# Biases off the tensor engine, values projected by head half, and a new step order in a four-layer gated attention and expert kernel

## The diff under test

The output bias, multiplied by its gate at the start, is added to x by POOL in a new step `p_bias` after the normalisation; the logits' bias is added by VectorE as it copies the logits out. Both bias matmuls go. The columns of Wv are sorted by side, and each half of the partitions receives only its own 64 columns, in one bank instead of two; VectorE copies them in four operations instead of eight. The mask of the scores is read as rows of 128 repeated 4 times instead of rows of 64 repeated 8 times. Some 40 times in the table `AT` change. All of one kind, cut:

```diff
-    "p_load": [-0.982] * 4,
+    "p_load": [-0.922, -0.764, -0.93, -0.93],
-    "q_scores": [-0.394] * 4,
-    "scores_each": [0.1, 0.1, 0.069, 0.1],
-    "q_neg": [-0.06, -0.06, -0.06, -0.138],
+    "q_scores": [-0.394, -0.394, -0.394, -0.419],
+    "scores_each": [0.087, 0.1, 0.069, 0.1],
+    "q_neg": [0.0, -0.06, -0.06, -0.163],
-    "f_rstd": [1.24] * 4,
+    "f_rstd": [0.746] * 4,
-    "u_high": [0.12] * 4,
-    "u_two": [0.28] * 4,
+    "u_high": [0.12, 0.12, 0.12, 0.311],
+    "u_two": [0.28, 0.28, 0.28, 0.853],
+    "p_bias": [-0.5] * 4,
...
             def p_v(layer, b):
-                for half in range(2):
-                    k, bank = ring(f"v{half}", layer, b)
-                    ring_free(pe, k)
-                    for i in range(4):
-                        tb = 4 * half + i
-                        for copy in range(2):
-                            last = mm(bank[64 * copy:64 * copy + 64, i * 128:i * 128 + 128],
-                                      ctxT[:, 64 * tb:64 * tb + 64], w_att[:, layer, 2, :], start=True, stop=True)
-                    last.then_inc(filled, 1)
+                k, bank = ring("v", layer, b)
+                ring_free(pe, k)
+                for tb in range(2 * NT):
+                    for h in range(2):
+                        last = mm(bank[64 * h:64 * h + 64, 64 * tb:64 * tb + 64], ctxT[:, 64 * tb:64 * tb + 64],
+                                  w_att[:, layer, 2, 64 * h:64 * h + 64], start=True, stop=True, skip_group_check=True)
+                last.then_inc(filled, 1)
...
-                    mm(bank[:, :].rearrange("p (h k) -> p h k", h=8), ident_bf[:, :],
-                       mask(layer, b, t)[:, 0, :].unsqueeze(1).to_broadcast([128, 8, SEQ]), start=True, stop=False, skip_group_check=True)
+                    mm(bank[:, :].rearrange("p (j n) -> p j n", j=4), ident_bf[:, :],
+                       mask(layer, b, t).rearrange("p h k -> p (h k)").unsqueeze(1).to_broadcast([128, 4, 2 * SEQ]),
+                       start=True, stop=False, skip_group_check=True)
...
-                row = {0: 0, 2: 128, 3: 256}.get(layer)
-                last = mm(bank[:, 0:128], attT[:, t % 2, :], w_att[:, layer, 3, :], start=True, stop=row is None)
-                if row is not None:
-                    last = mm(bank[:, 0:128], ones_row[:, :], rows[:, row:row + 128], start=False, stop=True)
-                last.then_inc(filled, 1)
+                mm(bank[:, 0:128], attT[:, t % 2, :], w_att[:, layer, 3, :], start=True, stop=True).then_inc(filled, 1)
...
                     last = mm(bank[:, t * E:t * E + E], xnT_f[:, t * 128:t * 128 + 128], w_rt[:, at:at + E],
-                              start=True, stop=row is None)
-                    if row is not None:
-                        last = mm(bank[:, t * E:t * E + E], ones_row[:, :], rows[:, row:row + E], start=False, stop=True)
+                              start=True, stop=True)
...
+            def p_bias(layer, b):
+                if layer in out_bias:
+                    wait(gp, p_xn, layer, b, 1)
+                    x = tile_x(b, 0, NT).rearrange("p (t d) -> p t d", d=D)
+                    g_.tensor_tensor(x, x, out_bias[layer].unsqueeze(1).to_broadcast([128, NT, D]), ALU.add).then_inc(x_bias.sem, 1)
...
+                if layer in logits_bias:
+                    copied = v.tensor_tensor(to, src, logits_bias[layer].unsqueeze(1).to_broadcast([128, NT, E]), ALU.add)
+                else:
+                    copied = v.tensor_copy(to, src)
```

More of the change, by code:

```diff
@@ L62 @@
     "q_out": [0.55, 0.55, 0.55, 0.508],
-    "tile_each": [0.2] * 4,
-    "p_load": [-0.982] * 4,
-    "p_mask": [-0.46, -0.55, -0.787, -0.55],
+    "tile_each": [0.2, 0.2, 0.2, 0.226],
+    "p_load": [-0.922, -0.764, -0.93, -0.93],
+    "p_mask": [-0.56, -0.65, -0.787, -0.65],
     "p_stats": [-1.0] * 4,
     "p_aggr": [-0.98] * 4,
-    "p_rstd": [-0.965] * 4,
+    "p_rstd": [-0.949, -0.965, -0.965, -0.965],
     "p_norm": [-0.95] * 4,
[L70 to L73, removed]
-    "q_scores": [-0.394] * 4,
-    "scores_each": [0.1, 0.1, 0.069, 0.1],
-    "q_neg": [-0.06, -0.06, -0.06, -0.138],
+    "p_turn": [-0.9, -0.877, -0.9, -0.9],
+    "p_q": [-0.84, -0.817, -0.84, -0.84],
+    "p_k": [-0.78, -0.757, -0.78, -0.78],
+    "p_v": [-0.051, 0.1, 0.1, 0.1],
+    "q_scores": [-0.394, -0.394, -0.394, -0.419],
+    "scores_each": [0.087, 0.1, 0.069, 0.1],
+    "q_neg": [0.0, -0.06, -0.06, -0.163],
     "f_stats": [1.21] * 4,
     "f_aggr": [1.225] * 4,
-    "f_rstd": [1.24] * 4,
+    "f_rstd": [0.746] * 4,
     "f_norm": [1.304] * 4,
-    "f_turn": [1.225, 1.3, 1.3, 1.3],
+    "f_turn": [1.225, 1.287, 1.3, 1.3],
     "f_logits": [1.35] * 4,
-    "r_start": [0.4, 0.4, 0.4, 0.409],
-    "r_pick": [0.45] * 4,
+    "r_start": [0.4, 0.4, 0.4, 0.406],
+    "r_pick": [0.518, 0.45, 0.45, 0.45],
     "r_rank": [0.55] * 4,
@@ L87 @@
     "r_scatter": [0.708, 0.61, 0.507, 0.61],
-    "scatter_each": [0.05] * 4,
+    "scatter_each": [0.049, 0.053, 0.05, 0.05],
     "routed": [1.65] * 4,
@@ L92 @@
     "apart": [0.13] * 4,
-    "u_load": [-0.152, -0.2, -0.2, -0.2],
+    "u_load": [-0.152, -0.09, -0.2, -0.2],
     "u_one": [0.07] * 4,
@@ L97 @@
     "u_norm": [0.12] * 4,
-    "u_high": [0.12] * 4,
-    "u_high_each": [0.073] * 4,
-    "u_two": [0.28] * 4,
-    "u_one_each": [0.06] * 4,
+    "u_high": [0.12, 0.12, 0.12, 0.311],
+    "u_high_each": [0.063, 0.063, 0.073, 0.073],
+    "u_two": [0.28, 0.28, 0.28, 0.853],
+    "u_one_each": [0.063] * 4,
+    "p_bias": [-0.5] * 4,
     "p_out": [-0.75] * 4,
     "p_in": [-0.68] * 4,
-    "u_store": [0.33] * 4,
+    "u_store": [0.33, 0.33, 0.409, 0.33],
     "act p_turn": [0.0] * 4,
@@ L109 @@
     "act q_low": [0.01, 0.032, 0.01, 0.01],
-    "act q_high": [0.01] * 4,
-    "act q_oturn": [0.02] * 4,
+    "act q_high": [0.01, 0.01, 0.01, 0.029],
+    "act q_oturn": [0.019] * 4,
     "act f_turn": [0.01] * 4,
@@ L116 @@
     "act u_two": [0.02] * 4,
-    "dve q_scores": [0.01] * 4,
-    "dve p_q": [0.03] * 4,
-    "dve p_k": [0.03] * 4,
+    "dve q_scores": [0.01, 0.01, 0.01, 0.047],
+    "dve p_q": [0.009] * 4,
+    "dve p_k": [0.03, 0.033, 0.03, 0.03],
     "dve p_v": [0.01] * 4,
     "dve q_pv": [0.02] * 4,
-    "dve q_out": [0.012] * 4,
-    "dve f_logits": [0.02, -0.024, 0.02, 0.02],
+    "dve q_out": [0.012, 0.012, -0.009, 0.012],
+    "dve f_logits": [0.009, -0.035, 0.009, 0.009],
     "dve u_turn": [0.03] * 4,
[L125 to L129, removed]
+    "dve u_one": [0.03, 0.03, 0.03, -0.009],
+    "dve u_high": [0.04, 0.038, 0.025, 0.04],
+    "dve u_two": [0.027] * 4,
+    "sp w_split": [-0.122] * 4,
+    "dve w_split": [0.041, 0.05, 0.05, 0.018],
     "split_each": [0.2] * 4,
@@ L154, in block_times @@
         in_order(at, "p_load", "p_k")
+        in_order(at, "p_norm", "p_bias")
         in_order(at, "p_mask", "q_scores")
@@ L231, in schedule @@
             i = layer * NB + b
-            for name in ("p_load", "p_mask", "p_stats", "p_aggr", "p_rstd", "p_norm", "p_turn", "p_q", "p_k", "p_out", "p_in", "p_v", "q_neg",
+            for name in ("p_load", "p_mask", "p_stats", "p_aggr", "p_rstd", "p_norm", "p_bias", "p_turn", "p_q", "p_k", "p_out", "p_in", "p_v", "q_neg",
                          "f_stats", "f_aggr", "f_rstd", "f_norm", "f_turn", "f_logits"):
@@ L301, in ring_uses @@
     if name == "p_v":
-        return [("v0", "dve"), ("v1", "dve")]
+        return [("v", "dve")]
     if name == "f_turn":
@@ L377, in count, with build @@
         return self.base[layer] + b * self.n[layer] + k
-def build(nc, x_in, ctx_in, m0_in, m2_in, m3_in, watt_in, wmoe_in, wrt_in, rows_in, cols_in, bc_in,
+def build(nc, x_in, ctx_in, m0_in, m2_in, m3_in, watt_in, wmoe_in, wrt_in, cols_in, bc_in,
           gb_in, rb_in, cst_in, tmp_in, out):
@@ L406, in build @@
         staging = sb("staging", [128, PIECE])
-        rows = sb("rows", [1, 416])
         cols = sb("cols", [128, 8])
-        bc = sb("bc", [128, 2 * D + 8 + 8])
+        bc = sb("bc", [128, 2 * D + 8 + 8 + 32 + 3 * D])
         cst = sb("cst", [128, 498])
@@ L491, in build @@
         expert_col = cst[0:16, 480:481]
+        logits_bias = {1: bc[:, 272:288], 3: bc[:, 288:304]}
+        out_bias = {0: bc[:, 304:432], 2: bc[:, 432:560], 3: bc[:, 560:688]}
         ps = [ctx.enter_context(nc.psum_tensor(f"ps{i}", [128, 512], F32)) for i in range(8)]
@@ L514, in build @@
         rc_ok = signal("sums_inverted", 4)
+        x_bias = signal("out_bias_added", [1, 0, 1, 1])
         f_stat, f_mom, f_var, f_rsd = signal("f_stats"), signal("f_moments"), signal("f_var_eps"), signal("f_rstd")
@@ L630, in _ @@
             sp.dma_start(bc[:, :], bc_in[0, :].partition_broadcast(128)).then_inc(in_c, 16)
-            sp.dma_start(rows[:, :], rows_in).then_inc(in_c, 16)
             sp.dma_start(w_rt[:, :], wrt_in).then_inc(in_c, 16)
@@ L666, in p_load @@
                 if old:
-                    sp.wait_ge(filled, RING[("v1",) + old] + 1)
```

(50 more changed lines are left out.)

## The program it belongs to

```python
# one layer, in outline
a = softmax(mask(q k^T * scale)) v          # q from layernorm(x), k and v from ctx
x = x + tanh(g_xattn) * (a @ Wo + bo)
logits = layernorm(x) @ Wr + br             # br in layers 1 and 3 only
x = x + tanh(g_ffn) * sum_over_top2(w_e * expert_e(layernorm(x)))
```

## Where the time went without the edit

| | before |
|---|---|
| time, median of 3 | 4079.04 us |
| profiled execution: time, span | 4074.3 us, 4072.5 us |
| PE busy, matmuls | 3293.0 us (81%), 34780 |
| DVE busy | 2097.1 us (51%) |
| ACT busy | 1564.5 us (38%) |
| POOL busy | 1239.3 us (30%) |
| granted TensorE clock, mean | 0.754 of full speed |

### Its profile

How to read it: one execution, slowest core, us unless ns; L and a number is a source line. 1 busy time by engine, 2 the same in 40 slices (tenths; PEclk the granted TensorE clock), 3 DMA queues, 4 the chain that set the end, 5 groups by cost and what they waited for, 6 DMA issues and landing times. The chain is left out here.

```text
span 4072.5 us, 93095 instructions
## 1 busy us (share of the span) xinstructions
PE 3293.0 (81%) x34780; PEld 2400.7 (59%) x34780; DVE 2097.1 (51%) x6292; ACT 1564.5 (38%) x2639; POOL 1239.3 (30%) x1384
## 2 busy tenths in 40 slices
PE   3888888898888888888888888989889888897331
PEld 1556666666665566665666666667666666666231
DVE  2344556555656566566655665544445544543332
ACT  1212223323344455444444544544344344433121
POOL 1003151515151515142423324032132241331433
PEclk8666888778878777677788889877787667766555
DMA  5223343434343434333333324223132232331121
GB/s 177 64 54 85 81 109 102 118 78 112 79 110 85 112 89 122 95 88 97 103 88 97 90 78 107 75 67 87 51 86 69 57 98 64 83 81 35 51 64 47
DMA packets 658451, 349.64 MB, mean 86 GB/s; under 512 B 330709, under 2 KB 631014, under 8 KB 657382
## 3 DMA queue, kind: packets, MB, share of 16 engines
q1 hardware_dynamic: 625256, 276.52, 26.2%
q0 software_dynamic: 32768, 67.17, 5.9%
HBM read 186.18 MB, written 157.31 MB: 84 GB/s over the span
## 5 line engine op out<-in xcount | busy, mean ns | idle before, releaser
L1680 POOL DMA_INDIRECT x_slots<-xn_f,idx x512 | 504.3, 985 | 501.9 <-issue 185.9
L1692 POOL DMA_INDIRECT yg<-y_slots,idx x512 | 494.5, 966 | 364.3 <-issue 263.5
L1085 ACT ACTIVATE probT<-ps 128x512 f32<-128x512 f32 x640 | 377.4, 596 | 455.9 <-PE ps L829 444.7
L1344 DVE TENSOR_REDUCE q_mx<-ps 128x8 f32<-128x512 f32 x512 | 339.7, 687 | 330.5 <-PE ps L797 329.3
L843 PE MATMUL ps<-v_diag,probT 128*64 128x18 f32 x10240 | 429.3, 233 | 0.4 <-DVE carry L1538 0.4
L843 PEld LDWEIGHTS ps<-v_diag,probT 128*64 128x64 f32 x10240 | 405.1, 168 | 41.3 <-issue 20.8
L1655 POOL TENSOR_SCALAR p_ve<-p_mv 128x4 f32<-128x4 f32 x64 | 14.8, 232 | 1170.2 <-DVE p_mv L1254 1169.9
L1019 PE MATMUL ps<-w_hi,h_hi 128*128 (+3 forms) x1216 | 289.7, 255 | 80.2 <-DVE h_lo L1621 79.1
L826 PEld LDWEIGHTS ps<-q_stack,k_diag 128*128 128x128 f16 x4096 | 239.9, 113 | 123.0 <-issue 81.7
L829 PE MATMUL ps<-q_nmT,sel_head 32*128 32x128 bf16 x2560 | 301.5, 249 | 0.0
L979 PE MATMUL ps<-x_hi,w_hi 128*128 128x128 f16 x1152 | 264.1, 252 | 38.1 <-DVE x_lo L1558 37.7
(11 more groups left out here) (216 smaller groups left out, 6909.4 us busy)
## 6 DMA issues: line engine op xcount, KB each, us to landing
xg<-x_slots SPq DMA_DIRECT2D x176, 256.0 KB
y_slots<-ysb SPq DMA_DIRECT2D x176, 256.0 KB
scratch_q<-q_hl SPq DMA_DIRECT2D x256, 128.0 KB
scratch_k<-k_hl SPq DMA_DIRECT2D x256, 128.0 KB
q_stack<-scratch_q SPq DMA_DIRECT2D x64, 512.0 KB
k_diag<-scratch_k SPq DMA_DIRECT2D x1024, 32.0 KB
ctxT<-ctxT_dram SPq DMA_DIRECT2D x64, 256.0 KB
staging<-w_moe_dram SPq DMA_DIRECT2D x76, 128.0 KB
```

The costliest lines, as they stand in the source:

```text
L1085: act_(probT[:, use % PROBS, 4 * half:4 * half + 4, :].rearrange("p j n -> p (j n)"), bank[:, :], ACT.Exp, scale=SCORE_SCALE[layer]).then_ ...
L1344: v.tensor_reduce(q_mx[:, p, t, 8 * half:8 * half + 8], bank[:, :].rearrange("p (h k) -> p h k", h=8), AX.X, ALU.max).then_inc(read["dve"], 1)
L1680: g_.indirect_dma_start(x_slots[p][:, :], bass.IndirectOffsetOnAxis(ap=idx[:, p, k, t:t + 1], axis=0), xn_f[:, slot, t % NT, :], None).the ...
L1692: g_.indirect_dma_start(yg[:, t % NT, k, :], None, y_slots[p][0:128 * SLOT_TILES[layer], :], bass.IndirectOffsetOnAxis(ap=idx[:, p, k, t:t ...
```

## Expected

The prediction took TensorE, busy 3293 of 4072.5 us, to bound the kernel. Its sum, written as 4079 - 185 (biases) - 50 (values) - 40 (order) + 10 (new waits) = 3794, became 3800 us, range 3680 to 3930 us.

## Timing with the edit

Change in run time: -7.4%.

| | before | after |
|---|---|---|
| time, median (lowest to highest) | 4080.64 us (4074.24 to 4083.8) | 3779.11 us (3773.47 to 3785.89) |
| ratio to before, 95% interval | | 0.9264 (0.9242 to 0.9285) |
| span of the profiled execution | 4072.5 us | 3780.8 us |
| PE busy, records | 3293.0 us, 34780 | 2956.9 us, 34140 |
| PE idle (span less busy) | 779.5 us | 823.9 us |

The kernel is 301 us faster (3779.11 against 4080.64, each the median of four executions). TensorE's busy time fell by 336 us, more than the span, and its idle time rose by 44 us.

A forecast was written before the change was run, and what follows sets the result against it.

The forecast's parts named there:

- work taken off TensorE: Bias matmuls and half the value projection's columns removed: 185 and 50 us, 235 us removed in all.
- 10 us for new waits: Kernel-wide allowance: 10 us lost to new waits, entered as +10 in the sum.
- The order: Layer 3's second matmuls move far behind the activation, attacking the 83.7 us waited there; 40 us counted.
- The biases: One-row bias matmuls of output projection (114.9 us) and logits (69.9 us) go; serial, so all 185 us count.
- The values: Value projection, 64 columns for 128 in 2048 records: saving between nothing and 65 us, 50 taken.
- The mask: Scores' mask read 128 wide brings nothing: the exponent step's 128-wide read takes 484 ns against 471.
- The danger named: In-order engines, new orders and a POOL step behind scatters stall TensorE over 235 us; end near 4110 us; slower 0.03.
- The wait for the normalised front: TensorE's 123.0 us wait, which the new order was to leave almost where it was.

## Looking back

### Why the total was right and its parts were not

The prediction of 3800 us, 3680 to 3930, held the measured 3779 us, with faster as the forecast way. Its terms did not: it put 235 us on work taken off TensorE and a net 30 us on the new order. (Taken off 4079 us they give 3814 us; the sum of 3794 us that it writes takes the 10 us for new waits off instead of adding them.) The four combinations of work and order say otherwise. Each against the kernel before timed beside it, the new work in the old order took 4.3% off (3894 us), the old work in the new order 3.7% (3917 us), both together 7.4% (3779 us). So the gain has two causes of like size: less TensorE work, and the new order, in which two of the forty or so new numbers do nearly all. That the total came out so near is luck: the removed work was sized too high, the order too low, and the two errors cancelled.

In what follows a size in us is the difference of medians. The kernel before moved by up to 19 us between the groups of runs, so the size by the ratios to it is given as well.

**The order, sized at 40 us less 10 for new waits, was the step that failed most.** The place was named rightly: layer 3's expert units. The two numbers are `u_high` and `u_two` of layer 3, which set when a unit's transposes of the activation and its second matmuls run; they went from 0.12 to 0.311 and from 0.28 to 0.853 of a block, far behind the unit's first matmuls. With these two alone in the old table the kernel went from 3894 to 3782 us; taken out of the finished kernel, 3779 became 3914 us. They are worth 112 to 135 us (102 and 156 by the ratios). The prediction counted half of one wait, 83.7 us on the activation, and saw neither the second wait of the same chain nor the clock. That second wait, in the kernel before (line and releaser, total us, times, longest us):

```profile
PE ps L1019 <- DVE h_lo L1621: 79.1, 44, 4.0
```

TensorE's instructions in one unit near the end of the kernel before (columns: start us, length us, engine, line, operation, in brackets the idle time ahead and what ended it):

```profile
3851.32 1.09 PE L991 MATMUL ps<-cst,act 128*128 128x128 f32 x4 [4.33 <-DVE act L1602]
3855.59 0.29 PE L1019 MATMUL ps<-w_hi,h_hi 128*128 x1 [3.17 <-DVE h_lo L1621]
3857.35 1.06 PE L924 MATMUL ps<-cst,xg 128*128 128x128 f32 x4
3859.97 0.29 PE L959 MATMUL ps<-w_hi,x_hi 128*128 x1 [1.56 <-DVE x_lo L1558]
3866.20 1.09 PE L991 MATMUL ps<-cst,act 128*128 128x128 f32 x4 [4.34 <-DVE act L1602]
```

The second matmuls (L1019), the next unit's first ones (L959) and its transposes of the activation (L991) wait one after the other: 3.17, 1.56 and 4.34 us, 9.07 of the 14.88 us from 3851.32 to 3866.20. Near the end of the kernel after:

```profile
3689.40 0.63 PE L988 MATMUL ps<-cst,act 128*128 128x128 f32 x4 [2.13 <-DVE act L1607]
3689.99 0.23 PE L956 MATMUL ps<-w_hi,x_hi 128*128 x1
3690.05 0.22 PE L957 MATMUL ps<-w_hi,x_lo 128*128 x1
3690.11 0.22 PE L958 MATMUL ps<-w_lo,x_hi 128*128 x1
...
3691.64 0.31 PE L1016 MATMUL ps<-w_hi,h_lo 128*128 x1
3691.74 0.31 PE L1016 MATMUL ps<-w_lo,h_hi 128*128 x1
3691.85 0.31 PE L1016 MATMUL ps<-w_hi,sel_rows 128*128 x1
...
3693.24 1.01 PE L921 MATMUL ps<-cst,xg 128*128 128x128 f32 x4
3696.53 0.63 PE L988 MATMUL ps<-cst,act 128*128 128x128 f32 x4 [2.29 <-DVE act L1607]
```

The second matmuls (L1016) now come straight behind a later unit's first ones (L956) and wait for nothing: their operands were made while TensorE did other work. Of the three waits one of 2.29 us is left, and a unit takes 7.13 us instead of 14.88. Not every unit of the stretch is that short: further ahead transposes still start 15.4 us apart, and one wait for gathered inputs lasts 14.4 us. Over the kernel the wait of the second matmuls fell from 79.1 to 8.6 us, and the stretch behind layer 3's last masked score matmul from 339.9 to 263.3 us.

Nearly half of what the two numbers gave the old order, 59 of 125 us between the profiled executions, lies in the stretch ahead, from layer 3's first masked score matmul to its last, and there they took no idle time off. Put into the old order, they left it at 156 and 159 us and cut busy time from 890 to 828 us for nearly the same records (10423 and 10391) while the granted clock rose from 0.76 to 0.81. Both levels of the clock can be read in the lines above. In the unit of the kernel before, where TensorE pauses three times and the granted clock is 0.50, the matmuls of 128 columns start 0.107 us apart, the 1.2 GHz level. In the kernel after, where the granted clock is 0.76 from 3682.2 to 3718.5 us, the first ones start 0.06 us apart (3689.99, 3690.05, 3690.11), the 2.4 GHz level, and later ones 0.107 us again. The Trainium skill, "TensorE: Matmul & The Clock Gate", Part 1, gives 1.2 and 2.4 GHz as the levels and says that activity releases the throttle. The trace agrees on the levels. In the stretch ahead the busy share was 85% at 0.76 and 84% at 0.81, so the busy share by itself doesn't tell the clock, and what raised it there stays open.

**The biases, sized at 185 us, were worth 109 (131 by the ratios).** The groups were read rightly: put back, the one-row matmuls hold TensorE for 176 us and the logits matmuls beside them 19 us more. But TensorE's idle time fell by 108 us when they came back (823.9 to 715.7), so 3779 became 3888 us and not 3964. The step that failed is "I count all 185 us": TensorE had 780 us idle before, and with waits about, a matmul that is removed does not give the end all of its busy time. Two causes remain for the idle time, and no run parts them. The matmuls may have stood where TensorE waits for the same producers anyway. Or the POOL addition that replaces the output bias makes waits, since it went when the matmuls came back: the wait for the normalised front fell from 141.2 to 114.1 us, and one ahead of the scores' mask, without a releaser in the profile, from 125.3 to 94.9. A kernel with neither the matmuls nor the addition was not run.

**The values, sized at 50 us, were worth 11 (28 by the ratios), hardly resolved.** Their group fell by 75 us, from 150.8 to 76.2, where the prediction, from attention matmuls of 18 columns at 42 ns, allowed 65 at most. Part of that is the clock: with the new work in the old order, at 0.76, the group took 82.8 us, 40 ns for each record. With the 128 columns back the kernel took 3790 against 3779 us. In the profiled executions the group was 56 us longer, but the rest of TensorE's work took 50 us less, at a higher granted clock: 0.793 to 0.805 in the four executions with 128 columns, 0.784 to 0.787 in those with 64. Whether the wider matmuls themselves raise the clock is not shown. A group's busy time at a mixed clock isn't a price for the span.

**The mask, sized at nothing, stayed at nothing** by its rows: 459 ns against 471, with the untouched mask matmul beside it moving alike, 473 against 484, and the median is 390 ns before and after. It was not tried alone.

**The danger named, new waits on in-order engines, appeared in small, but was sized too low at 10 us.** The wait for the normalised front was to stay almost where it was; it grew from 123.0 to 141.2 us. In the kernels that have the POOL addition it is 131 to 147 us, in the two others with the new order 110 and 114. The wait ahead of the scores' mask grew from 88.3 to 125.3 us; it is over 120 us only in the three kernels that have both the addition and the new times of the attention, and 82 to 95 us in the others. The timeline of the kernel after in layer 0, on VectorE:

```profile
314.08 1.34 DVE L1259 TENSOR_SCALAR xn_f<-xs,f_mv,f_rs 128x128 f32<-128x128 f32 x4 [2.54 <-POOL f_rs L1663]
361.21 1.98 DVE L1259 TENSOR_SCALAR xn_f<-xs,f_mv,f_rs 128x128 f32<-128x128 f32 x4 [0.70 <-POOL f_rs L1663]
```

The same stretch of the kernel after on POOL:

```profile
360.07 1.04 POOL L1663 TENSOR_TENSOR f_rs<-f_ve,neg_half 128x4 f32<-128x4 f32 x1
361.08 1.26 POOL L1672 TENSOR_TENSOR xs<-xs,bc 128x512 f32<-128x512 f32 x1
```

The addition starts right behind the step that VectorE waits for, and VectorE's four normalisations beside it take 1.98 us where a set without an addition beside it takes 1.34. This happened to 14 of the 256 normalisations and cost VectorE 11 us in all, less than the wait for them grew; the rest of that growth is not explained. What the waits cost at the end was not measured by itself; it is contained in the 109 us.

### What to carry to other kernels

Where each engine runs its steps in a fixed order, a matmul that needs the result of a chain through VectorE, POOL and ScalarE belongs behind the independent matmuls of the next units; two numbers of such a lag were worth 112 to 135 us here, against 138 us for all the removed work in the same order. Price a removed matmul by its busy time only where its engine has no idle time close by: here a third to a half of it came back as idle time. And when an order and some work change together, run the four combinations before explaining the sum.

### What was not expected of the hardware

POOL's addition of 128x512 float32 takes 1.27 us (48 of them, 60.9 us), and a VectorE normalisation (128x128 float32, SBUF to SBUF) that runs into it is held until it ends. In the kernel after this befell 14 of the 256: they take 1144 ns in the mean, 1282 at most, and each ends 82 to 84 ns after the addition. The other 242 take 354 ns in the mean; in the same kernel with the biases back on TensorE, and so without the additions, all 256 take 353 ns, 578 at most. An operation of VectorE that read its large operand from PSUM was not held: 24 of those that normalise the experts' activation ran beside an addition, at a median of 403 ns like the other 168. The Trainium skill, "SBUF — State Buffer", Terms, says of the port pair that VectorE and GpSimd share that it is held for a whole instruction and that the other one blocks; these rows agree with the blocking, and do not show the port.

Reordering alone changed TensorE's busy time: the same 34780 records took 3293.0 us at a granted clock of 0.754 and 3232.5 us at 0.773.
